# Gated attention experts: weighting the tokens before the products, or the products after them

### Which function is being tuned?

```python
# hidden_states = layernorm(x); E = 16, HID = HD = 128; rw: gate weights (b, t, E)
rw = _gating(hidden_states, sim_matrix, gates).reshape(b, t, E)
q = jnp.einsum('btc,ech,bte->bth', hidden_states, q_proj, rw)
k = jnp.einsum('btc,ech,bte->bth', hidden_states, k_proj, rw)
v = jnp.einsum('btc,ech,bte->bth', hidden_states, v_proj, rw)
scores = jnp.einsum('bqh,bkh->bqk', q, k) * scale
scores = jnp.where(causal[None], scores, -jnp.inf)
attn = jax.nn.softmax(scores, axis=-1)
ao = jnp.einsum('bqk,bkh->bqh', attn, v)
out = jnp.einsum('bth,ehc,bte->btc', ao, o_proj, rw)
```

### What was edited?

The tokens of a tile (128) become the stationary operand, unweighted, in high and low parts. The weights of all experts stream past in chunks of 512 columns: 12 products of three matmuls for q, k and v per tile (96 in all), and then 4 per tile for the output projection (32). Each product stands alone in one of 6 PSUM banks. The even ones are copied by ScalarE with the gate weight as scale, in segments of one expert each, and added up by GpSimd; the odd ones are weighted and accumulated by VectorE; VectorE joins the two sums. The attention of a tile is threaded into the products of the next tile at fixed places. The softmax denominator goes into the gate weights of the output. The gate rows and their matmuls are gone, gates and the layer norm are done for all 8 tiles ahead of the gating, and the splitting of the expert weights moves to the sublayers before. Each tile of the output is stored by itself.

```diff
-        causal_at = [(1, 2, 3, 4, 5, 6, 7, 8, 9), (1, 2, 3, 5, 6, 8, 9, 10, 11)]
+        CHUNK = 512
+        QKV = 3 * C
+        PER_TILE = E * QKV // CHUNK
+        FIRST_OUT = NT * PER_TILE
+        NPROD = FIRST_OUT + NT * E * C // CHUNK
+        RING = 6
+
+        def product_of(n):
+
+            if n < FIRST_OUT:
+                t, c = divmod(n, PER_TILE)
+                pair, r = divmod(c, 6)
+                return t, 2 * pair + r % 2, r // 2
+            t, quad = divmod(n - FIRST_OUT, E * C // CHUNK)
+            return t, quad, None
+
+        def segments(n):
+
+            t, g, c = product_of(n)
+            if c is None:
+                return [(4 * g + k, 0, C, k * C) for k in range(4)]
+            out = []
+            p = c * CHUNK
+            while p < (c + 1) * CHUNK:
+                e, a = divmod(p, QKV)
+                z = min(QKV, a + (c + 1) * CHUNK - p)
+                out.append((4 * g + e, a, z, p - c * CHUNK))
+                p += z - a
+            return out
...
+        def attention_at(n, offset):
+
+            t, rest = divmod(n - offset, PER_TILE)
+            return t - 1 if rest == 0 and 0 <= t - 1 < NT else None
...
+            def weight_low(e):
+                pool.wait_ge(S("w_hi"), e + 1)
+                pool.tensor_tensor(WEl[:, e, :, :], WE[:, e, :, :], WEh[:, e, :, :].bitcast(F32), ALU.subtract).then_inc(S("w_lo"), 1)
+
+            for e in range(4):
+                weight_low(e)
+            ln_batch(3, 0)
+            for e in range(4, 6):
+                weight_low(e)
+            ln_batch(3, 1)
...
+            for e in range(6, E):
+                weight_low(e)
             for e in range(0, E, 4):
                 pool.wait_ge(S("o_hi"), e // 4 + 1)
                 pool.tensor_tensor(OEl[:, e:e + 4, :], OE[:, e:e + 4, :], OEh[:, e:e + 4, :].bitcast(F32), ALU.subtract).then_inc(S("o_lo"), 1)
-            for m in range(2 * E + 1, 4 * E, 2):
-                low_part(m)
...
+            for b in range(B):
+                sl = slice(b * T, (b + 1) * T)
+                pool.wait_ge(S("xhi"), b + 1)
+                pool.tensor_tensor(XTl[:, sl], XNT[:, sl], XTh[:, sl].bitcast(F32), ALU.subtract).then_inc(S("xlo"), 1)
+
+            for t in range(NT):
+                acc = ACP[:, t % 2, :]
+                for pair in range(2):
+                    def part(e):
+                        return YS[:, pair, e * QKV:(e + 1) * QKV]
+                    for e in range(4):
+                        if pair == 0 and e == 0:
+                            continue
+
+                        pool.wait_ge(S("y_act"), 6 * t + 3 * pair + ((e + 1) * QKV - 1) // CHUNK + 1)
+                        if pair == 0 and e == 1 and t >= 2:
+                            pool.wait_ge(S("qkvn"), t - 1)
+                        first = part(0) if pair == 0 and e == 1 else acc
+                        added = pool.tensor_tensor(acc, first, part(e), ALU.add)
+                        if e == 3:
+                            added.then_inc(S("y_sum"), 1)
+                            pool.wait_ge(S("y_sum"), 2 * t + pair + 1)
+                        else:
+                            link(added)
+            for t in range(NT):
+                po = PO[:, t % 2, :]
+                pool.wait_ge(S("y_act"), FIRST_OUT // 2 + 2 * t + 2)
+                if t >= 2:
+                    pool.wait_ge(S("out_ready"), t - 1)
+                pool.tensor_tensor(po, YS[:, t % 2, 0:CHUNK], YS[:, t % 2, CHUNK:2 * CHUNK], ALU.add).then_inc(S("y_sum"), 1)
+                pool.wait_ge(S("y_sum"), 2 * NT + t + 1)
+                link(pool.tensor_tensor(po[:, 0:2 * C], po[:, 0:2 * C], po[:, 2 * C:4 * C], ALU.add))
+                pool.tensor_tensor(po[:, 0:C], po[:, 0:C], po[:, C:2 * C], ALU.add).then_inc(S("o_sum"), 1)
...
+            def weight_high(e):
+                if e == 0:
+                    act.wait_ge(S("ld_we"), 16 * 12)
+                    act.wait_ge(S("pv"), NI)
+                act.activation(WEh[:, e, :, :], WE[:, e, :, :], ACT.Copy).then_inc(S("w_hi"), 1)
...
                 act.activation(SG[:, n % 2, :], bank(2 * (n % 2)), ACT.Silu).then_inc(S("silu"), 1)
                 if n == HC - 1:
                     take_tokens(2, 1, 4)
+                weight_high(n)
             take_tokens(3, 0, 4)
+            weight_high(6)
+            weight_high(7)
             take_tokens(3, 1, 5)
+            weight_high(8)
...
-            def high_part(m):
-                act.wait_ge(S("xe"), m + 1)
-                if m >= NX:
-                    act.wait_ge(S("expert"), m - NX + 1)
-                act.activation(XEh[:, m % NX, :], XE[:, m % NX, :], ACT.Copy).then_inc(S("xhi"), 1)
...
+            act.wait_ge(S("ln4_T"), 1)
+            act.activation(XNT[:, 0:T], bank(2), ACT.Copy).then_inc(S("ln4_XT0"), 1)
+            act.wait_ge(S("ln4_XT0"), 1)
+            act.activation(XTh[:, 0:T], XNT[:, 0:T], ACT.Copy).then_inc(S("xhi"), 1)
+            act.wait_ge(S("ln4_XT1"), 1)
+            act.activation(XTh[:, T:2 * T], XNT[:, T:2 * T], ACT.Copy).then_inc(S("xhi"), 1)
+            act.wait_ge(S("gshift"), 1)
+            act.activation(g3[:, :, :], gs[:, :, :], ACT.Exp).then_inc(S("gexp"), 1)
...
+            def weighted_copy(n):
+
+                t, g, c = product_of(n)
+                act.wait_ge(S("product"), n + 1)
+                if n == 0:
+                    act.wait_ge(S("rw"), 1)
+                if c is not None:
+                    slot, w, base = g // 2, RW, c * CHUNK
+                    if c == 0 and t:
+                        act.wait_ge(S("y_sum"), 2 * t + slot - 1)
+                else:
+                    slot, w, base = t % 2, RWO, g // 2 * CHUNK
+                    act.wait_ge(S("rwo"), t + 1)
+                    if g == 0:
+                        act.wait_ge(S("y_sum"), 2 * NT + t - 1)
+                for e, a, z, off in segments(n):
+                    last = act.activation(YS[:, slot, base + off:base + off + z - a], bank(2 + n % RING, z - a, off), ACT.Copy,
+                                          scale=w[:, t, e:e + 1])
+                last.then_inc(S("y_act"), 1)
+
+            for n in range(NPROD):
+                if n % 2 == 0:
+                    weighted_copy(n)
+                t = attention_at(n, 4)
+                if t is not None:
+                    act.wait_ge(S("qk_turned"), t + 1)
+                    act.activation(qkT[:, :, t * R:(t + 1) * R], bank(0, 2 * R).rearrange("p (a r) -> p a r", a=2), ACT.Copy).then_inc(S("qkT"), 1)
+                t = attention_at(n, 8)
+                if t is not None:
+                    w = (t % TB + 1) * R
+                    act.wait_ge(S("cnm"), t + 1)
+                    if t:
+                        act.wait_ge(S("pc_turned"), t)
+                    act.activation(PC[:, 0:w], bank(1, w), ACT.Exp, bias=cnm[:, t:t + 1], scale=SC1, accum_out=cden[:, t:t + 1]).then_inc(S("pc"), 1)
+                t = attention_at(n, 10)
+                if t is not None:
+                    w = (t % TB + 1) * R
+                    act.wait_ge(S("pc_turned"), t + 1)
+                    if t:
+                        act.wait_ge(S("cpv"), t)
+                    act.activation(PCT[:, 0:w], bank(0, w), ACT.Copy).then_inc(S("pcT"), 1)
+                t = attention_at(n, 14)
+                if t is not None:
+                    act.wait_ge(S("cpv"), t + 1)
+                    act.activation(AOh[:, t * R:(t + 1) * R], bank(1, R), ACT.Copy).then_inc(S("ao_hi"), 1)
...
-
-            def weights_row(m):
-                b, e = m // E % 2, m % E
-                if m >= 2:
-                    pe.wait_ge(S("xe"), m - 1)
-                pe.matmul(bank(6 + m % 2), SEL[:, e, :], RWT[:, b * T:(b + 1) * T], start=True, stop=True).then_inc(S("wrow"), 1)
...
-            def product(k, hi, lo, m, first, end):
-
-                xh, xl = XEh[:, m % NX, :], XEl[:, m % NX, :]
-                pe.matmul(bank(k), hi, xh, start=first, stop=False)
-                pe.matmul(bank(k), lo, xh, start=False, stop=False)
-                return pe.matmul(bank(k), hi, xl, start=False, stop=end)
...
-            def expert(m):
...
-                pe.wait_ge(*low_ready(m))
-                first, end = e == 0, e == E - 1
-                if ph < 2:
-                    for q in range(3):
-                        last = product(3 * ph + q, WEh[:, e, q, :], WEl[:, e, q, :], m, first, end)
+            ln_turn_batch(4, 1, 3)
+            pe.wait_ge(S("simn"), 1)
+            for t in range(NT):
+                if t % TB == 0:
+                    pe.wait_ge(S(f"ln4_XT{t // TB}"), 1)
+                last = pe.matmul(bank(0, E, t * E), XNT[:, t * R:(t + 1) * R], SIMN[:, :], start=True, stop=True)
+            last.then_inc(S("logits"), 1)
+
+            def product(n):
+
+                t, g, c = product_of(n)
+                k = 2 + n % RING
+                if n >= RING:
```

(268 more changed lines are left out.)

226 lines of the change are left out of this document (41 added, 185 removed).

### Where does the old version spend its time?

One profiled execution on the slowest core, in us unless ns is written; L12 is line 12 of the kernel. 1 busy time (PEld: TensorE's weight loads), 2 busy tenths in 40 slices (PEclk: granted clock), 3 DMA queues, 4 the chain that ended last, 5 costly groups with the idle time before them and its releaser, 6 DMA issues.

```text
span 347.4 us, 3792 instructions
## 1 busy us (share of the span) xinstructions
PE 262.1 (75%) x1158; PEld 172.7 (50%) x1160; DVE 246.4 (71%) x578; ACT 138.3 (40%) x300; POOL 113.3 (33%) x143
## 2 busy tenths in 40 slices
PE   1377787698867887259654435999799899999994
PEld 0244554444534355154421322777577587768652
DVE  6969645889843368763667767989964675499992
ACT  3033654344454411331406333353433343276562
POOL 3696065355374101400000130464410111124562
PEclk9996788879998799656975555899999999999999
DMA  7597000000000000000000000000000000000011
GB/s 217 105 291 192 0 3 0 0 0 2 1 0 2 0 0 0 2 1 0 0 0 1 2 0 0 0 1 2 0 0 2 0 1 3 0 0 2 0 31 30
DMA packets 16084, 7.73 MB, mean 22 GB/s; under 512 B 2945, under 2 KB 15937, under 8 KB 16065
## 3 DMA queue, kind: packets, MB, share of 16 engines
q1 hardware_dynamic: 14641, 6.40, 7.3%
q10 hardware_dynamic: 1424, 1.10, 1.0%
HBM read 6.97 MB, written 0.52 MB: 22 GB/s over the span
## 4 chain that ended last, share of the span: by engine, by line
PE 53%; DVE 28%; ACT 7%; issue 6%; POOL 3%; DMA 1%; POOLq 0%; SPq 0%; ACTq 0%; DVEq 0%
PE PS L1046 7%; PE PS L1048 6%; PE PS L1047 6%; PE PS L659 6%; PE PS L1041 3%; PE PS L765 3%; PE PS L774 2%; PE PS L887 2%; PE PS L772 2%; PE PS L734 2%; DVE XN L1168 2%; DVE XEl L1611 2%; PE PS L979 2%; PE PS L895 2%; DVE mx L1258 2%
## 5 line engine op out<-in xcount | busy, mean ns | idle before, releaser
L594 ACT ACTIVATE XEh<-XE 128x512 fp32r<-128x512 f32 x64 | 40.0, 630 | 55.5 <-DVE XE L1602 34.9
L1046 PE MATMUL PS<-XEh,WEh 128*128 128x512 f32 x96 | 44.5, 463 | 0.3 <-DVE XEl L1611 0.3
L1047 PE MATMUL PS<-XEh,WEl 128*128 128x512 f32 x96 | 38.2, 398 | 0.0
L1048 PE MATMUL PS<-XEl,WEh 128*128 128x512 f32 x96 | 38.2, 398 | 0.0
L1611 DVE TENSOR_TENSOR XEl<-XE,XEh 128x512 fp32r<-128x512 f32 x48 | 34.7, 724 | 4.5 <-ACT XEh L594 3.9
L383 POOL TENSOR_SCALAR PT<-PT 128x512 f32<-128x512 f32 x40 | 25.1, 628 | 39.0 <-ACT PT L497 37.3
L339 POOL TENSOR_SCALAR vare<-mv 128x4 f32<-128x4 f32 x8 | 1.5, 193 | 101.3 <-DVE mv L1163 101.1
L497 ACT ACTIVATE PT<-PS 128x512 f32<-128x512 f32 x40 | 22.6, 596 | 23.2 <-PE PS L765 22.5
L1258 DVE TENSOR_REDUCE mx<-PS 128x4 f32<-128x616 f32 x32 | 24.3, 795 | 7.9 <-PE PS L734 7.5
L411 POOL TENSOR_TENSOR XEl<-XE,XEh 128x512 fp32r<-128x512 f32 x16 | 20.6, 1288 | 25.5 <-ACT XEh L594 24.4
L1041 PE MATMUL PS<-RWT,SEL 96*128 96x512 bf16 x64 | 25.7, 404 | 0.9 <-DVE RWT L1586 0.5
(11 more groups left out here) (293 smaller groups left out, 576.6 us busy)
## 6 DMA issues: line engine op xcount, KB each, us to landing
WE<-in_L_ffn_q_proj SPq DMA_DIRECT2D x4, 256.0 KB, 4.9
WE<-in_L_ffn_k_proj SPq DMA_DIRECT2D x4, 256.0 KB, 4.9
WE<-in_L_ffn_v_proj SPq DMA_DIRECT2D x4, 256.0 KB, 5.1
OE<-in_L_ffn_o_proj SPq DMA_DIRECT2D x4, 256.0 KB, 4.9
X<-in_x SPq DMA_DIRECT2D x2, 256.0 KB, 3.1
WL<-in_L_xattn_W_f ACTq DMA_DIRECT2D x1, 512.0 KB, 5.2
out<-X SPq DMA_DIRECT2D x2, 256.0 KB, 2.2
WL<-in_L_xattn_W_f ACTq DMA_DIRECT2D x1, 256.0 KB, 5.5
```

Source lines behind the costliest of these rows:

```text
L594: act.activation(XEh[:, m % NX, :], XE[:, m % NX, :], ACT.Copy).then_inc(S("xhi"), 1)
L1046: pe.matmul(bank(k), hi, xh, start=first, stop=False)
L1047: pe.matmul(bank(k), lo, xh, start=False, stop=False)
L1048: return pe.matmul(bank(k), hi, xl, start=False, stop=end)
```

### How fast was the old version?

| | |
|---|---|
| time, median of 3 (lowest to highest) | 349.62 us (346.56 to 350.52) |
| profiled execution: time, span | 349.13 us, 347.4 us |
| busy: TensorE, VectorE, ScalarE, GpSimd | 262.1, 246.4, 138.3, 113.3 us |
| chain that ended last: TensorE, VectorE, ScalarE, issue, GpSimd | 53%, 28%, 7%, 6%, 3% |

### What did the forecast say?

TensorE was taken to set the pace, with waits for attention: gates at 214 us, 6 for tile 0, 90 for seven tiles, 28 output, 5 tail, called a span of 346, time 348, taken as 346 us; range 332 to 362.

### Did it help?

New time over old: 1.044, so slower.

The changed kernel takes 363.93 us (median of 4, 362.01 to 364.21) against 349.24 us before: a ratio of 1.044, 95% interval 1.039 to 1.049. It is slower, and above the forecast range. The profiled execution took 362.01 us with a span of 360.2 us.

A forecast was written before the change was run, and what follows sets the result against it.

The forecast's parts named there:

- the output: Output projection after the tiles: about 3.2 us a tile by VectorE's four 0.30 us segments; 28 us with the last attention.
- the time that TensorE is busy in a tile: TensorE in each q, k, v tile: 8.3 us for products and 1.6 for attention, before about 3 of waits.
- the rest of the first tile: Tile 0 after the gates of all tiles are ready: 6 us.
- 64 gate spreads: TensorE's gate matmuls among the experts of the old kernel, 0.23 us each: 15 us go.
- the weighting ahead of each expert: VectorE's scaling and splitting in front of each expert in the old kernel: goes, without a size of its own.
- floor at some 102 us: TensorE from first expert to end: 384 products, 88 us, about 102 with causal attention; up to 30 us could be won.
- Eviction: Copying products out of PSUM: ScalarE about 0.8 us, VectorE about 0.9, below TensorE's 1.4 for two products.
- three handovers: Attention waits in TensorE's order per tile: join about 1 us, copy of turned q and k 1.3, exponentials 0.9.
- the tail: End of the kernel, last term of the sum: 5 us.
- The forecast's way to the other side: TensorE, 75% busy, loses its clock; a fifth of products at half clock adds some 18 us: 364 us; slower 0.30.
- the weight splits: Splitting expert weights in ScalarE's earlier steps, 0.51 us each: adds 3 us ahead of the experts.
- The gates: Gates of all tiles, ahead of the experts: ready about 214 us, as before near 211 plus 3.

### Why was the prediction wrong?

The forecast was 346 us (332 to 362), faster at 0.48; the changed kernel took 363.9 against 349.2. The main cause of the measured outcome is the placing of the attention between the products: with its steps moved to other places, so that four of the five results that other engines hand back to TensorE have one to three products' time more to get ready, and none has less than three, and nothing else changed, the kernel took 334.0 us, 30 us less, and was 4.4% faster than the kernel before. The restructuring itself was a gain that the waits turned into a loss. The forecast had these waits at about their size and still came out faster; what failed in it is the output, the time that TensorE is busy in a tile, and the rest of the first tile.

- **What the change removes.** The forecast took out 64 gate spreads and the weighting ahead of each expert, and put the floor at some 102 us for products and attention. For the tiles that holds: with the steps apart a tile took 10.3 us, near the 9.9 us (8.3 for products, 1.6 for attention) that the forecast had without waits.
- **Eviction.** The forecast took 0.8 us of ScalarE and 0.9 of VectorE per product against 1.4 for two products of TensorE. Measured for q, k and v were 0.84 and 1.00, and with the steps apart TensorE was busy 70.7 of 72.4 us over seven tiles: there eviction is not the limit. In the output it is, as the forecast had it, but dearer (below).
- **The tiles.** The forecast named three handovers (join, copy of q and k, exponentials), about 3 us, and 12.9 us a tile. All three came, and a fourth that it had left out: the scores of a tile also wait until VectorE has taken the low part of the previous tile's attention from the same bank, 6.7 us in three times, up to 2.8 each. Yet all four together left TensorE idle for 2.8 us a tile, no more than forecast. A tile took 13.7 us because TensorE was busy for 10.9 us of it and not 9.9: over seven tiles 6 us more than forecast (96 against 90). Two stretches at half clock, which bring the granted clock to 0.96 over the 96 us, are by estimate 3.8 us (0.04 x 96) of the 7 us more that it was busy; the rest is not assigned.
- **The output.** This term failed most: 28 us, where 38.3 were measured up to the last join, and 5 for the tail, where 2.3 were; 33 against 40.6. VectorE's segment was priced at 0.30 us, from a plain add of 128 columns in PSUM; the weighted add took 0.35, and 0.39 from start to start, so a tile took 3.6 to 3.8 and not 3.2 us. The last attention's handovers fell onto the first output tiles, one of which took 9.4 us with part of it at half clock. With half of VectorE's segments left out the kernel took 358.5 us, 5.4 less, some 2 of them because its clock stayed full in that tile.
- **The clock.** The forecast's way to the other side, 364 us, had the right time by luck, as its road was another. It had TensorE lose its clock for a fifth of the products at 75% busy, 18 us. The granted clock was 0.96 over seven tiles in which TensorE was busy for 80%, and 0.87 in the output: it fell after stops of 3.3, 1.9 and 2.8 us, though not after another of 2.0, and stayed at half for 3 to 6 us each time, 12 us in all, which by estimate cost half of that, 6 us. The Trainium skill, "TensorE: Matmul & The Clock Gate", section "What's actually happening", gives 1.2 and 2.4 GHz as the two states. The granted clock was 0.50 or 1.00 of full speed in these stretches, with products at 0.43 and 0.23 us, which agrees. Most of the loss was waiting, not a slow clock.
- **The start.** 3 us were forecast for the weight splits in ScalarE's earlier steps; the chain shows 1 us (195.92 to 196.87 for the start of the last sum ahead). The gates came at 214.1 us, as forecast. From there to the first join the forecast had 6 us; it took 9.5, as GpSimd's seven adds of 1.0 us, one behind the other, end only at 223.5 us. That VectorE's first join waits for this chain was not in the forecast.

The forecast's terms do not add up to its own span: 214, 6, 90, 28 and 5 make 343 us, and 346 only if the 3 us of the weight splits, already in the 214, are counted again. Against 343 the measured 360.2 us are 17 more: 3.5 in the first tile, 6 in the seven tiles, 10.3 in the output, less 2.7 in the tail. The 3 us counted twice hid the first tile's miss by luck. From a time of 348 us the forecast was then rounded down by 2, on the guess that waits overlap.

### What carries over to other kernels?

Work of another kind that is threaded into a matmul stream needs, between each step and the one that uses its result, as many products as the whole handover lasts. By the numbers here that is the eviction ahead of it in ScalarE's order (0.84 us) and the copy itself (0.3 to 0.9 us) against 0.7 us per product, so two to three products; at one and two products the handovers cost waits, and the join, which stands behind GpSimd's adds as well, even at four; at three, and six for the join, they almost did not. (Only one such placing was tried. How much of the gain is distance, and how much that a copy no longer stands behind the newest eviction, is open.) When a restructured kernel comes out slower, read the tensor engine's waits by name before giving up the structure: if the evicting engines are idle too, moving the steps is worth trying first. Here it turned a kernel 4% slower than before into one 4% faster. And a forecast should be added up once more from its terms before it is believed.

### What did the runs show of the hardware?

- VectorE's weighted add from PSUM (product times gate weight plus sum, fp32) took 0.35, 0.48 and 0.62 us for 128, 256 and 384 columns, and ScalarE's scaled copy 0.37, 0.47 and 0.58. 128 columns more cost VectorE 0.13 us, so by estimate some 0.2 us lie in each segment whatever its width. Four segments of 128 cost VectorE 1.4 us where its plain multiply of a whole bank of 512 took 0.68 in the kernel before.
- In the changed kernel a stop of 2.8 us, behind 4.5 us in which TensorE had been busy for 4.3, was followed by products at 0.43 us for some 4 us and a scores step of 2.05 us that takes 1.13 elsewhere. With half of VectorE's output segments left out the same stop, behind the same work, was followed by a full clock: the tenth matmul behind the scores began 3.0 us after the start of the scores, against 5.7. So this stop cost its own length and, in one of the two executions, again almost as much.
- The length of a stop alone did not decide. Over the changed kernel and its variants the granted clock fell to half after stops of 1.9, 2.0, 2.8 and 3.3 us and stayed full after others of 2.0 and 2.8.
